# Expert routing on VectorE in the first step instead of over three steps

**Trace summary.** One profiled execution on the slowest core, in us unless ns is written; L12 is line 12 of the kernel. 1 busy time (PEld: TensorE's weight loads), 2 busy tenths in 40 slices (PEclk: granted clock), 3 DMA queues, 4 the chain that ended last, 5 costly groups with the idle time before them and its releaser, 6 DMA issues.

```text
span 382.3 us, 7548 instructions; the slowest of 8 cores (370.6 to 382.3 us)
## 1 busy us (share of the span) xinstructions
PE 309.2 (81%) x2372; PEld 253.4 (66%) x2372; DVE 251.3 (66%) x757; ACT 200.8 (53%) x653; POOL 163.3 (43%) x190
## 2 busy tenths in 40 slices
PE   5655675798967478868899999978879899999994
PEld 5634563676745357755788788656768887878873
DVE  4759787998952679659787779852698332233441
ACT  2345754977650011158878878763434344645542
POOL 4505654995962143409676569663000021111232
PEclk9858986999988699989999999965789989999999
DMA  6524367556654556854756375353413221210011
GB/s 144 175 27 106 51 137 113 94 91 157 141 74 92 138 141 150 195 81 99 95 84 128 105 96 79 66 88 83 92 49 125 53 53 42 42 26 15 15 42 42
DMA packets 50727, 34.67 MB, mean 91 GB/s; under 512 B 28152, under 2 KB 45184, under 8 KB 50688
## 3 DMA queue, kind: packets, MB, share of 16 engines
q1 hardware_dynamic: 48992, 27.64, 39.0%
q0 software_dynamic: 1120, 5.51, 4.1%
q10 hardware_dynamic: 576, 1.05, 1.1%
HBM read 27.55 MB, written 6.63 MB: 89 GB/s over the span
## 4 chain that ended last, share of the span: by engine, by line
PE 35%; DVE 30%; DMA 11%; ACT 9%; issue 8%; SPq 5%; POOL 1%; ACTq 0%; DVEq 0%; POOLq 0%
DVE conv L1151 9%; PE bank L467 7%; DMA masked_scratch<-big 5%; DVE inv_col L1279 5%; DVE elim L1272 4%; PE bank L667 3%; ACT junk L860 2%; DVE decay L1157 2%; PE bank L507 2%; PE bank L546 2%; PE bank L552 2%; PE bank L626 2%; PE bank L577 2%; PE bank L681 2%; SPq L344 2%
## 5 line engine op out<-in xcount | busy, mean ns | idle before, releaser
L1151 DVE SCALAR_TENSOR_TENSOR conv<-bank,conv_w,conv 128x256 f32<-128x256 f32 (+3 forms) x128 | 82.0, 642 | 22.3 <-ACT tap L892 14.1
L467 PE MATMUL bank<-xh,w_lo 128*128 128x512 f32 (+1 forms) x96 | 42.1, 439 | 21.3 <-DVE conv L1151 21.3
L1555 POOL TENSOR_TENSOR rs<-rs,half 128x2 f32<-128x2 f32 x16 | 13.9, 868 | 94.3 <-DVE rs L1248 94.3
L886 ACT ACTIVATE conv<-bank,conv_w 128x512 f32<-128x512 f32 (+1 forms) x48 | 29.5, 617 | 25.5 <-PE bank L467 23.4
L467 PEld LDWEIGHTS bank<-xh,w_lo 128*128 128x128 f32 x96 | 19.7, 205 | 27.3 <-DVE conv L1151 24.4
L467 PE MATMUL bank<-xl,w_hi 128*128 128x512 f32 (+1 forms) x96 | 37.1, 387 | 0.0
L467 PE MATMUL bank<-xh,w_hi 128*128 128x512 f32 (+1 forms) x96 | 37.1, 386 | 0.0
L507 PE MATMUL bank<-big 128*128 128x128 f32 (+1 forms) x128 | 30.4, 363 | 7.1 <-DVE big L1189 4.7
L1563 POOL TENSOR_TENSOR conv<-conv,tap 128x509 f32<-128x509 f32 x16 | 25.7, 1609 | 24.3 <-DVE conv L1151 24.3
L1272 DVE TENSOR_TENSOR elim<-blocks,inv_col 128x110 f32<-128x110 f32 (+35 forms) x122 | 26.8, 259 | 13.7 <-DMA blocks<-masked_scratch 7.2
L681 PE MATMUL bank<-xnT,moe_w 128*128 128x256 f32 x112 | 29.9, 417 | 2.1 <-DMA moe_w<-in_moe_w 2.1
(11 more groups left out here) (174 smaller groups left out, 803.6 us busy)
## 6 DMA issues: line engine op xcount, KB each, us to landing
moe_w<-in_moe_w SPq DMA_DIRECT2D x14, 384.0 KB, 5.4
w_raw<-in_W_heads POOLq DMA_DIRECT2D x14, 384.0 KB, 5.4
decay<-eg_rows_scratch SPq DMA_DIRECT2D x16, 256.0 KB, 6.6
masked_scratch<-big SPq DMA_DIRECT2D x16, 256.0 KB, 2.7
cum<-cum_rows_scratch SPq DMA_DIRECT2D x16, 128.0 KB, 8.0
w_z<-in_W_z SPq DMA_DIRECT2D x16, 128.0 KB, 2.2
w_out<-in_W_out SPq DMA_DIRECT2D x16, 128.0 KB, 2.2
inv_t_scratch<-inv_col SPq DMA_DIRECT2D x2, 512.0 KB, 3.2
```

The costliest lines, as they stand in the source:

```text
L467: last = nc.tensor.matmul(PJ[m % 2][:, 0:WIN - n0], x[:, a % NSPLIT, col:col + P], y[:, k, n0:WIN], start=(i == 0), stop=(i == len(parts) ...
L886: nc.scalar.activation(ACC[:, ACC_AT[j]:ACC_AT[j] + n], PJ[m % 2][:, skip:skip + n], ACT.Copy, scale=scale).then_inc(S["t0"], 1)
L1151: nc.vector.scalar_tensor_tensor(out=acc, in0=src, scalar=w, in1=acc, op0=ALU.mult, op1=ALU.add).then_inc(S[name], 1)
```

**Starting point.**

| what | value |
|---|---|
| median of 3 runs | 382.7 us (381.35 to 385.32) |
| time of the profiled execution | 384.06 us |
| its span (slowest core, core 7) | 382.3 us; the eight cores 370.6 to 382.3 us |
| busy share TensorE / VectorE / ScalarE / GpSimd | 81% / 66% / 53% / 43% |
| chain that ended last: TensorE / VectorE / DMA / ScalarE / issue | 35% / 30% / 11% / 9% / 8% |
| broadcast of the decays, 256 KB, issue to landing | 6.6 us (median of 16) |
| mean granted clock, core 7 | 0.905 |

**Reference program.**

```python
xn = _layernorm(x, axis=-1)
s = _L0_attn_ref(xn, ...)          # 16 heads: 4-tap causal convolution of q, k, v, silu, gated delta rule, gate, norm, W_out
g = _silu(_L0_ffn_ref(xn, ...))    # mixture of 8 experts, 2 per token, and a shared expert
x = x + s * g

# the routing inside _L0_ffn_ref
logits = x @ gate_w
scores = jax.nn.softmax(logits, axis=-1)
topk_w, topk_idx = jax.lax.top_k(scores, K)          # K = 2 of E = 8
comb = jnp.zeros((T, E), dtype=x.dtype)
comb = comb.at[jnp.arange(T)[:, None], topk_idx].add(topk_w)
routed = jnp.einsum('teh,ehd,te->td', g, w_down, comb)
```

**Modification.** All sixteen routing operations are issued in step 0, after slot 3 (so after the last query tap of head 0) and ahead of the first value tap. `COMB_STEP`, the step in which `cb` is turned, becomes 1 where it was 3, and the store and the first load of its rows follow it two steps earlier too.

```diff
-ROUTE_AT = {0: range(0, 5), 1: range(5, 10), 2: range(10, 16)}
+ROUTE_AT = {0: range(16)}
 COMB_STEP = max(ROUTE_AT) + 1
...
                     masked(a2, 2)
                 slot_end(t, 3)
 
+                for i in ROUTE_AT.get(t, ()):
+                    route(i)
                 if live(a1):
                     conv(a1, VAL, 1)
                 if live(p1):
...
                     masked(a2, 3)
                 if live(a1):
                     conv(a1, VAL, 2)
-                for i in ROUTE_AT.get(t, ()):
-                    route(i)
                 slot_end(t, 4)
```

**Estimate beforehand.** It took the early steps to be bound by a loop through VectorE, TensorE and ScalarE, with the routing on it. Saving 12.5 us less 0.3 us gave 370.5 us; allowing for longer plain steps, 372.0 us, range 368.5 to 378.0 us.

**Outcome.** Faster: a run takes 3.0% less time than it did.

Across four runs each, the changed kernel takes 372.23 us (median, 370.5 to 372.48) where the kernel before takes 384.01 us (381.35 to 388.18; one more run of it than the table above has). The ratio is 0.9702, with a 95% interval of 0.9609 to 0.9796: faster by 2.0% to 3.9%. All ratios and intervals here leave out executions in a slower state of the chip, so they can differ a little from the ratio of the medians. The profiled execution took 372.48 us; its slowest core is core 0 with a span of 370.2 us, and core 7, from which the rows of before were read, has 364.3 us where it had 382.3 us.

The account below looks back on a forecast made before the run.

Parts of the forecast that it names:

- the chain of waits: Early steps: VectorE's key taps release TensorE's value projection, then ScalarE's tap, then the value taps; routing lies on it in full.
- the added work: Step 0, before the first value tap: sixteen operations make 3.2 us, 2.96 us fit VectorE's idle time, about 0.3 us added.
- The sum: Over the three routing steps: 12.5 us saved less 0.3 us added, so 12.2 us less, to 370.5 us.
- The term for the plain step: A step without routing, read from step 3 of the kernel before: 8.53 us, three such steps 25.6 us.
- longer plain steps: Early steps without routing may be a little longer than step 3, so 372.0 us expected instead of 370.5 us.
- The way to the other side: Early steps run ahead of transfers, above all the decay broadcast, and of the granted clock; time ends near 384 us.

**Why the prediction was right.**

**What bounds the early steps.** The prediction put the routing on the chain of waits in full, since it stood between the value taps of one head and the key taps of the next. That holds. On core 7 the sixteen operations, with the gaps between them, held VectorE for 3.2, 3.4 and 3.6 us in steps 0, 1 and 2 of the kernel before. With all sixteen in step 0 but still behind the value taps, so that their time remained exposed, the kernel was 5.3 us behind the changed one at the head of step 1, and still 5.9 us at the end. Once the routing is gone, the loop through TensorE and ScalarE no longer sets the step: VectorE was busy 8.80 of the 9.00 us from 38.00 to 47.00 us.

**Where the added work goes.** The prediction said that the operations are long only while GpSimd works, that in the new place, ahead of the first value tap of step 0, GpSimd is idle, and that they then take 3.2 us, nearly all inside an idle time of VectorE of 2.96 us. Measured: 3.27 us for the sixteen, none over 0.18 us, and the first value tap 0.36 us later, of which 0.21 us is a later start of the core. The cause of the long ones was shown by experiment. With three GpSimd multiplications added to the changed kernel at that very place, three of the sixteen became 1.27, 1.30 and 1.12 us long, the sixteen took 6.45 us, and the step after began 3.2 us later. Which ones can become long is read from their operands: of the sixteen, those with two inputs in SBUF, when they start while GpSimd's operation is running, and they end with it; the reductions keep 0.16 or 0.17 us. In the kernel before, VectorE at the end of step 2:

```profile
55.57 1.20 DVE L1317 TENSOR_TENSOR eqm<-eqm,rev 128x16 f32<-128x16 f32 x1
56.80 0.17 DVE L1319 TENSOR_REDUCE mx<-eqm 128x2 f32<-128x16 f32 x1
57.01 1.53 DVE L1321 TENSOR_TENSOR cb<-eqm,mx 128x16 f32<-128x16 f32 x1
```

and GpSimd in the same microseconds:

```profile
55.47 1.27 POOL L1563 TENSOR_TENSOR conv<-conv,tap 128x509 f32<-128x509 f32 x1
56.70 1.81 POOL L1487 TENSOR_TENSOR w_lo<-w_raw,w_hi 128x768 fp32r<-128x768 f32 x1
```

The first of VectorE's ends at 56.77 us with GpSimd's at 56.74 us, the third at 58.54 us with 58.51 us, and the reduction between runs through beside GpSimd. The Trainium skill (SBUF — State Buffer, "Who interferes with whom") says that a VectorE instruction with two SBUF inputs contends with a GpSimd instruction that reads SBUF, and that a reduction never does on this chip; both are seen here.

**The sum.** The prediction took the three steps at 38.11 us and three plain steps at 8.53 us each, so 12.5 us to save, less 0.3 us. Measured on the same core: 28.93 to 55.08 us, so 26.15 us, 12.0 us saved, less 0.36 us. The term for the plain step was a little too small: the first is 8.01 us long and the next two 9.04 and 9.10 us. The step it was read from had a decay scan of 1.49 us and 0.67 us from the value tap to the operation after it; in the two longer steps of the changed kernel these are 1.81 us and 0.85 or 0.88 us, which makes 0.5 us a step. The first plain step has its scan at 1.22 us. In the kernel before and in the changed one, VectorE:

```profile
46.06 1.22 DVE L1157 TENSOR_TENSOR_SCAN decay<-decay,ident 128x512 f32<-128x512 f32 x1
```

```profile
38.85 1.81 DVE L1157 TENSOR_TENSOR_SCAN decay<-decay,ident 128x512 f32<-128x512 f32 x1
```

The scan at 46.06 us started after GpSimd's operation had ended at 45.91 us, the one at 38.85 us while one was running until 39.58 us. The prediction had allowed 1.5 us for longer plain steps; they cost 0.6 us. That it named 372.0 us and 372.23 us were measured is closer than the sum earns: taken off the 382.7 us from which it started, the measured 11.6 us give 371.1 us, and the times of the kernel before alone scatter from 381.35 to 388.18 us.

**What the sum contained unseen.** The prediction took the saving per step whole, from one step's length to another's, and gave the routing's place on the chain as its only content. The routing itself was 10.2 us of it (3.2 + 3.4 + 3.6). The rest came from TensorE's clock. VectorE had waited for the value tap in steps 1 to 3:

```profile
41.00 0.75 DVE L1151 SCALAR_TENSOR_TENSOR conv<-bank,conv_w,conv 128x511 f32<-128x511 f32 x1 [1.83 <-ACT tap L892]
...
53.54 0.75 DVE L1151 SCALAR_TENSOR_TENSOR conv<-bank,conv_w,conv 128x511 f32<-128x511 f32 x1 [1.50 <-ACT tap L892]
```

and 1.84 us in step 3, together 5.2 us. These waits vanished for two reasons. The six matmuls of the value projection took 2.93, 2.60 and 2.93 us, most of them at the 1.2 GHz level after TensorE had idled 4.3 to 4.6 us, and take 1.67, 1.66 and 1.68 us at 2.4 GHz now: 3.5 us less. The other 1.7 us are no gain: in each of the three steps a small 128x4 operation between the key taps and the value tap (at 33.72 us in step 1) now stands beside GpSimd's weight split and takes 0.74 us where it took 0.16 us, so VectorE comes that much later to its value tap. Against the 10.2 and 3.5 us stand 1.2 us for longer scans in two steps and 0.4 us for the longer gap behind the value tap: 10.2 + 3.5 - 1.2 - 0.4 = 12.1 us beside the 12.0 us measured. The filler matmuls bear out the 3.5 us: the kernel before with nothing but these added in TensorE's idle time gained 3.6 us by step 4.

The change also moves the turn of `cb` on TensorE, its copy and its store two steps earlier. The turn is two small matmuls, 0.38 us in all on core 7 in its new place; no run moves it alone, so what it is worth is not shown.

**The way to the other side** was that the early steps outrun their transfers and the gain is waited away. It hardly happened: the lead over before, averaged over the cores, was 12.1 us at step 4, 11.2 us at step 6 and 13.2 us at the end. Up to step 6 VectorE waited for the decay rows for 1.3 us on average, and for 0.9 us before. Nor was the clock lost: the mean granted clock of core 7 is 0.925, where it was 0.905. It is no idle fear, though, as the filler matmuls in the kernel before showed: there the wait for the decay rows grew to 2.5 us, a lead of 3.6 us at steps 4 and 5 became 2.0 us at step 6, and the total showed no gain (ratio 0.9983).

**The main cause** of the 3.0%: sixteen small operations, 10.2 us of the 12.0 us saved in three steps, left a place on VectorE where they stood on the loop from value taps to key taps, beside a busy GpSimd, for one where VectorE and GpSimd were both idle; 3.5 us more came from a value projection at the high clock, and 1.6 us were given back to GpSimd and a gap. The place within the step counts most. With the operations in the new place but still in three steps, 10.0 of the 12.1 us at step 4 were there, and the kernel took 0.971 of the time of before; with all of them in one step but in the old place it was 6.2 us, and 0.980. The two overlap and don't add, and by the totals alone the three-step kernel can't be told from the changed one.

**What to carry to other kernels.**

Before moving small work on a busy engine, look for a stretch in which that engine waits for another, and check in the same microseconds whether GpSimd is reading SBUF: a 0.17 us operation with two SBUF inputs took as much as 1.53 us here, until the GpSimd operation beside it had ended. Price a move by comparing a step that has the work with one that hasn't, since that difference holds the knock-on waits too, here a TensorE that fell to its low clock; summing the durations of the moved rows would have left them out. Then follow the lead step by step to the end, as it can be waited away behind a transfer.

**What was not expected of the hardware.**

- The contention costs GpSimd as well. Its value add takes 1.26 to 1.28 us where VectorE's scan comes later, and 2.11 us where the scan (30.37 us, 1.22 us long) is already running when it starts (30.55 us), as on core 7 of the changed kernel.
- Two inputs are not needed to be held: a 128x4 `tensor_scalar` on VectorE, which reads one tensor, takes 0.74 us at 33.72 us in the changed kernel and ends within 0.03 us of GpSimd's weight split (32.62 us, 1.81 us long); without GpSimd beside it the same operation takes 0.16 us.
- An idle time of 4.28 us on TensorE was followed by matmuls at 1.2 GHz, of 1.26 us by matmuls at 2.4 GHz; with 20 small matmuls in that idle time, 40 in the record and 4.63 us long, the value projection ran at the high clock.
